# Moving corner weights and window weights of a deformable convolution kernel from SBUF to PSUM

## The chip, the cores and the metric

The kernel runs on one core of one Trainium2 chip. The metric is the time of one execution on the device, in microseconds. The program is written for five engines that run their own instruction streams and meet in semaphores: PE (TensorE, matrix products and transposes), ACT (ScalarE), DVE (VectorE), POOL (GpSimd, here only the issuer of gathers) and SP (SyncE, which issues plain DMAs).

## What is computed

Eight images of 32 channels and 80 x 80 pixels pass three deformable 3x3 convolutions in a row. Each first makes offsets with an ordinary 3x3 convolution, then samples the image at nine shifted, fractional positions per pixel with bilinear weights, and then multiplies the samples with a 32 x 288 matrix. The core of the reference is this.

```python
def modulated_deform_conv(x, offset, mask, weight):
    off = offset.reshape(Bx, KK, 2, Hx, Wx)
    py = ys - PAD + ki + off[:, :, 0]
    px = xs - PAD + kj + off[:, :, 1]
    samp = bilinear_gather(x, py, px)
    samp = samp * mask[:, None]
    return jnp.einsum('bckhw,ock->bohw', samp, weight.reshape(Co, Cx, KK))
```

The first layer (L0) has no mask and ends in a batch norm and ReLU. The second and third (C1 and C2) have a mask, which is a sigmoid of nine more channels of the offset convolution, and they form a residual block.

## The kernel before

**Tiles and pairs.** The images are worked on in four pairs (0 to 3). An image is cut into 25 tiles of 16 x 16 pixels. A tile of a layer that is sampled by gathers ("g") works in four units; a unit is 128 pixels by nine taps. For each tap of a unit POOL issues one indirect DMA (L877) that fetches the four corner pixels of 128 positions from a table in HBM into G. That is nine gathers a unit and 36 a tile. Three instructions of DVE make a unit's samples from them: `scale` (L2058) multiplies G with the corner weights, `halve` (L2065) and `sum_up` (L2072) add the four corners into SUM. G has a slot for each of the four units, and POOL waits for `sum_up` before it gathers into the slot again. PE transposes SUM into the PSUM bank RED (L1121, L1193, L1315), ACT copies RED into SAMP (L1492, L1497), and PE multiplies SAMP with the matrix (L1143, L1206, L1327) into the PSUM bank OUT.

**Dense tiles.** Where offsets are small (L0), no gather is used: the pixel's whole neighbourhood is already in SBUF, and for every tap DVE multiplies a 3 x 3 window by nine weights (`weight_window`, L2243, 128 x 288 elements) into PROD. PE sums the nine products of a group of three taps by transposing them on top of each other into RED (`reduce_beside`, L1131, or L1105 in `consume_dense`). A unit has nine such products in three groups. The nine weights W9 of a tile are made at the end of the preparation of that tile (`tents`, L1861), the corner weights W4 of a gathered tile in `place` (L1945 to L1957).

**Half strips and strips.** The middle rows of C1 are done in half strips ("c") and a part of C2 in strips ("s"). There PE makes the tap values by a product (`taps_half`, L1174; `taps_of`, L1296) into a ring of PSUM banks TAP, and DVE multiplies each with a weight (L2158; L2051) and PE reduces the products (`reduce_half`, L1184; L1305). TAP holds three banks: BTP0, BTP1 and OUT[1]. Tap number c goes to bank c % 3 and PE waits until the product of tap c - 3 has been read.

**Preparation.** For each tile or strip, PE convolves the offsets into OFFC (`convolve_halves`, L1043), ACT evacuates them (`offsets`, L1471), PE transposes them into OFFT (`turn_offsets`, L1011), and DVE makes positions and weights out of OFFT (`locate`, L1901 to L1917, and `tents`, L1846 to L1861; for gathered tiles `place` writes the indices IDX that POOL waits for), while ACT makes the mask (L1484). Every DVE step of it adds to `prep_v`, PREP = 13 in all for each preparation.

**Order.** The order on each engine is written out by hand, by one function for each kind of step, under the same name on every engine. Up to 550 us only dense tiles of pair 0 run (`consume_dense`, "d"). From 550 to 5240 us the steps of pairs 0 to 2 follow the lists `MIXED_C`: "x" is `consume_pair`, one gathered C1 tile beside one dense L0 tile of the next pair; "f" is `consume_both`, one gathered tile beside one half strip; "d" is a dense tile alone. Each of the three pairs has 12 x, 8 f and 14 d steps, and one gathered tile alone. From 5240 to 6560 us pair 3 follows with f steps and some tiles by gathers alone. From 6560 us on, C2 runs in 48 rounds (`round_`, 12 for each pair), a round being one strip of four units with half of its work beside two units of a gathered tile (18 gathers) each time, plus one gathered tile by itself for each pair.

In `consume_pair` a unit b of the gathered tile and a unit b of the dense tile go together. PE's order is: turn the sums of the gathered unit, convolve or project, and then reduce the three groups of the dense unit. The preparation of the next gathered tile is convolved at b = 0, that of the next dense tile at b = 2.

**PSUM.** There are eight banks of 2 KB for each partition: BTP0, BTP1, OFFC, OFFT, RED0, RED1, OUT0, OUT1. The main path projects into OUT0 only.

Of the kernel before, what the change touches and what calls it, by code (L numbers as in the profile page):

```python
# [9 lines left out]
PAIRS = 4  # L10
# [9 lines left out]
CORNERS = 4  # L20
# [50 lines left out]
def build_program(nc, x, w_off, b_off, w_dcn, par, ident_d, base_y_d, base_x_d, bbase_d, out):  # L71
# [10 lines left out]
    with ctx:  # L82
# [16 lines left out]
        W4 = sb("W4", [128, 2, IDXS, CORNERS])  # L99
# [12 lines left out]
        WEIGHTS = [W4[:, 0], W4[:, 1], SIDE3[:, 4 * IDXS:8 * IDXS].rearrange("p (n s) -> p n s", s=CORNERS)]  # L112
# [18 lines left out]
        W9 = arena(1620, 648).rearrange("p (q n s) -> p q n s", q=2, n=IDXS)  # L131
# [74 lines left out]
        OFFC = ps("OFFC", [128, 512])  # L206
        OFFT = ps("OFFT", [128, 512])
# [3 lines left out]
        TAP = BTP + [OUT[1]]  # L211

# [701 lines left out]
        def _(pe):  # L914
            class on:
# [101 lines left out]
                def convolve_within(seg, t, q, n, md):  # L1017
                    pe.wait_ge(seg.z.off_evac, n)
                    on.convolve_halves(seg, t, q, n, md)
# [31 lines left out]

                def turn_within(seg, t, q, n, md, masks):
                    if masks is None:
                        pe.wait_ge(seg.z.prep_v, PREP * n)
                    elif seg.kind == "s":
                        pe.wait_ge(seg.z.mask_ready, masks)
                    else:
                        pe.wait_ge(seg.z.prep_v, PREP * (n - 1) + 1)
                    on.turn_offsets(seg, t, q, n, md)

                def turn_after_tile(seg, t, q, n, md, tile_prep):
                    pe.wait_ge(main.prep_v, PREP * (n - 1) + 2)
                    pe.wait_ge(main.mask_ready, tile_prep[4] + 1)
                    on.turn_offsets(seg, t, q, n, md)
# [82 lines left out]
                def consume_pair(step, dense):  # L1147
                    for b in range(UNITS):
# [5 lines left out]
                        if b == 1:  # L1154
                            on.turn_offsets(*step.prep)
                        if dense.prep and b == 2:
                            on.convolve_within(*dense.prep)
                        on.reduce_beside(dense, b)
                        if dense.prep and b == 3:
                            on.turn_after_tile(*dense.prep, step.prep)  # L1160
                    on.project_pair(step, dense, UNITS - 1)

                def taps_half(half, im, gr):
# [4 lines left out]
                    for j in range(TPG):  # L1168
                        k = TPG * gr + j
                        c = 18 * h + 9 * im + k  # L1170
                        if c >= TAPB:
                            pe.wait_ge(weighted1, c + 1 - TAPB)
                        row = strip_row(seg, t // 2) + t % 2 * 2 + k // 3 - 1 - BELOW1 - r0
                        nc.tensor.matmul(TAP[c % TAPB][:, 0:TAPW1], TX1[p][im][:, k, :],  # L1174
# [36 lines left out]
                def consume_both(step, half):  # L1211
# [23 lines left out]
                    if half.prep:  # L1235
                        on.convolve_within(*half.prep)
# [6 lines left out]
                    if half.prep:  # L1243
                        on.turn_after_tile(*half.prep, step.prep)
# [87 lines left out]
                def round_(now, before, sprep, gprep, closes):  # L1332
# [5 lines left out]
                    with pe.Fori(0, 1):  # L1338
                        for b in range(UNITS):
# [5 lines left out]
                            if sprep and b == 1:  # L1345
                                on.turn_within(*sprep, masks)
                            if gprep and b == 3:
                                on.turn_within(*gprep, masks)
                            on.taps_of(now, b, 1)
                            on.reduce(now, b, 0)  # L1350
                            if sprep and b == 0:
                                on.convolve_within(*sprep)
                            if gprep and b == 2:
                                on.convolve_within(*gprep)
# [32 lines left out]
        def _(act):  # L1387
            class on:
# [304 lines left out]
        def _(dve):  # L1693
# [12 lines left out]
            class on:  # L1706
# [135 lines left out]
                def tents(k, seg, t, q, n, md):  # L1842
# [505 lines left out]
```

## Time and profile before

| what | value |
|---|---|
| median of three executions | 9948.4 us (9929.6 to 9985.1) |
| the profiled execution | 9949.2 us, span 9947.4 us |
| PE busy | 6863.3 us, 69% |
| DVE busy | 4838.8 us, 49% |
| ACT busy | 2210.3 us, 22% |
| POOL busy | 4911.6 us, 49% |
| gathers | 4752, 36 for each of 132 tiles |
| stage 0 to 550 us | DVE 439.5 us, POOL 14.1 us busy |
| stage 550 to 5240 us | PE 2930.5, DVE 2292.2, POOL 2273.6 us busy |
| stage 5240 to 6560 us | PE 877.8, DVE 469.1, POOL 726.2 us busy |
| stage 6560 to 9947 us | PE 2593.6, DVE 1638.0, POOL 1897.7 us busy |

In the rows below, a time is in microseconds unless ns stands beside it. "L877" is line 877 of the kernel. An arrow points from what is read to what is written. In a row of the timeline the start stands first, then the time from the first to the last instruction of the row, then the engine, the line, the operation, the tiles and how many instructions the row holds. The bracket says how long the engine sat idle before them and what ended that: an engine and a line, "issue" if nothing was waited for that the profile shows, or "remote" if it can't name the engine.

### The profile page before, as it was taken

To read this page: it belongs to the slowest core of one execution; us is meant where nothing else is said; L and a number is where in the kernel's file an instruction comes from. 1 tells how busy PE (TensorE), PEld (TensorE's weight loads), DVE (VectorE), ACT (ScalarE), POOL (GpSimd) and SP (SyncE) were. 2 spreads that over 40 slices of the span, in tenths; PEclk is the share of its full clock that TensorE was granted. 3 is DMA by queue.
4 is the path that set the end of the run, shared out by engine and by line. 5 is a ranking of instruction groups with operands and counts; after the bars stand their busy time and mean duration, and the time that the engine had idled before them with its cause. 6 is when DMAs were issued, how large, how long until landed. Compare 5 with 4: busy or idle time off the path is not lost. (4 is left out here: it accounts for less than half of the span.)

```text
span 9947.4 us, 125383 instructions
## 1 busy us (share of the span) xinstructions
PE 6863.3 (69%) x47333; PEld 5195.5 (52%) x47333; DVE 4838.8 (49%) x11336; ACT 2210.3 (22%) x3376; POOL 4911.6 (49%) x4765
## 2 busy tenths in 40 slices
PE   7946656656666664665765677768868876786876
PEld 7834445535555543544543444456646655564655
DVE  7844445535455543544553333445535544453544
ACT  1211111111111121111111112223323332332332
POOL 0044454445555535454445555545555555555655
PEclk9967777767777776777776777778878887887887
DMA  4322222222222212222221111122222222222222
GB/s 133 100 72 63 63 61 72 69 81 67 67 67 65 72 53 65 61 65 62 72 59 54 52 51 50 53 65 68 64 53 75 68 59 65 61 64 52 69 57 56
DMA packets 364107, 653.44 MB, mean 66 GB/s; under 512 B 112009, under 2 KB 270745, under 8 KB 355609
## 3 DMA queue, kind: packets, MB, share of 16 engines
q0 software_dynamic: 152064, 311.73, 12.2%
q1 hardware_dynamic: 211480, 333.92, 10.9%
q8 instruction: 388, 6.36, 0.3%
q14 instruction: 175, 1.43, 0.0%
HBM read 599.16 MB, written 46.15 MB: 65 GB/s over the span
## 5 line engine op out<-in xcount | busy, mean ns | idle before, releaser
L877 POOL DMA_INDIRECT G<-table,IDX x4752 | 4897.5, 1031 | 4989.0 <-DVE SUM L2072 3063.0
L2243 DVE TENSOR_TENSOR ARENA<-ARENA 128x288 f32<-128x288 f32 x3744 | 1437.7, 450 | 800.5 <-remote 507.1
L1043 PE MATMUL OFFC<-PAD,ARENA 128*54 128x128 f32 (+1 forms) x10944 | 969.1, 325 | 317.9 <-issue 273.0
L1296 PE MATMUL BTP<-PAD,ARENA 80*128 x2304 | 845.4, 492 | 396.1 <-issue 216.0
L1043 PEld LDWEIGHTS OFFC<-PAD,ARENA 128*54 128x54 f32 (+1 forms) x10944 | 784.6, 149 | 528.4 <-issue 472.3
L1105 PE MATMUL RED<-IDENT,ARENA 128*96 128x128 f32 x7344 | 931.7, 289 | 80.9 <-DVE ARENA L2243 67.7
L1105 PEld LDWEIGHTS RED<-IDENT,ARENA 128*96 128x96 f32 x7344 | 863.0, 134 | 141.7 <-issue 130.5
L1497 ACT ACTIVATE SAMP<-RED 96x384 f32<-96x384 f32 x688 | 333.7, 487 | 2472.3 <-remote 805.1
L1492 ACT ACTIVATE SAMP<-RED 96x384 f32<-96x384 f32 x528 | 256.9, 487 | 2808.7 <-remote 1947.7
L1296 PEld LDWEIGHTS BTP<-PAD,ARENA 80*128 80x128 f32 x2304 | 441.1, 214 | 561.8 <-issue 485.0
L1174 PE MATMUL BTP<-X 80*128 80x480 f32 x960 | 544.7, 692 | 213.5 <-ACT X L1441 113.1
L2158 DVE TENSOR_TENSOR ARENA<-BTP,X 128x480 f32<-128x480 f32 x336 | 219.4, 653 | 962.4 <-remote 471.9
L1305 PE MATMUL RED<-IDENT,ARENA 128*96 128x128 f32 x3840 | 572.9, 303 | 164.7 <-issue 86.2
L1143 PE MATMUL OUT<-SAMP,WDCN 96*32 96x128 f32 x1728 | 217.9, 349 | 669.6 <-issue 494.7
L1305 PEld LDWEIGHTS RED<-IDENT,ARENA 128*96 128x96 f32 x3840 | 473.3, 139 | 283.8 <-issue 129.9
L2058 DVE TENSOR_TENSOR G<-G,W 128x1152 f32<-128x1152 f32 x460 | 620.5, 1349 | 1.3
L1131 PE MATMUL RED<-IDENT,ARENA 128*96 128x128 f32 x3888 | 539.2, 297 | 89.8 <-issue 89.0
L1131 PEld LDWEIGHTS RED<-IDENT,ARENA 128*96 128x96 f32 x3888 | 468.1, 138 | 152.3 <-issue 142.7
L1143 PEld LDWEIGHTS OUT<-SAMP,WDCN 96*32 96x32 f32 x1728 | 150.4, 137 | 721.7 <-issue 512.3
L1471 ACT ACTIVATE OFFS<-OFFC,BOFF 54x128 f32<-54x128 f32 (+1 forms) x512 | 185.7, 363 | 1332.9 <-remote 535.5
L1296 PE MATMUL OUT<-PAD,ARENA 80*128 x1152 | 454.8, 479 | 12.6 <-issue 7.3
L1184 PE MATMUL RED<-IDENT,ARENA 128*96 128x128 f32 x2520 | 368.6, 299 | 75.9 <-issue 72.4
(215 smaller groups left out, 8320.2 us busy)
## 6 DMA issues: line engine op xcount, KB each, us to landing
ARENA<-wtab SPq DMA_DIRECT2D x208, 800.0 KB
G<-table,IDX POOLq DMA_INDIRECT x4752
ARENA<-xo SPq DMA_DIRECT2D x96, 720.0 KB
X<-xo SPq DMA_DIRECT2D x80, 360.0 KB
table<-TB SPq DMA_DIRECT2D x64, 384.0 KB
X<-x SPq DMA_DIRECT2D x3, 3200.0 KB, 17.9
out<-X SPq DMA_DIRECT2D x20, 320.0 KB
wtab<-TB SPq DMA_DIRECT2D x16, 384.0 KB
```

What stands on the lines that cost most here:

```text
L877: pool.indirect_dma_start(G[:, b, k, :], None, tables[seg.table], bass.IndirectOffsetOnAxis(ap=IDX[:, q, b * TAPS + k:b * TAPS + k + 1], a ...
L1043: last = nc.tensor.matmul(out_, WOFF[s][:, k, cols], in_, start=(k == 0), stop=(k == TAPS - 1 and not strip))
L1105: last = nc.tensor.matmul(RED[b % 2][0:TPG * C, gr * 128:(gr + 1) * 128], PROD[gr][:, sft, :], IDENT[:, :], start=(sft == 0), stop=(sft == ...
L1131: last = nc.tensor.matmul(RED[1][0:TPG * C, gr * 128:(gr + 1) * 128], PROD[gr][:, sft, :], IDENT[:, :], start=(sft == 0), stop=(sft == 8), ...
L1143: last = nc.tensor.matmul(out_slot(now.seg, now.po)[at:at + C, b // 2 * 128:(b // 2 + 1) * 128], WDCN[:, now.seg.s, gr, :], SAMP[:, x, gr, ...
L1174: nc.tensor.matmul(TAP[c % TAPB][:, 0:TAPW1], TX1[p][im][:, k, :], XT1[p][:, im, row:row + WY1, :].rearrange("p w c -> p (w c)"), start=Tr ...
L1184: last = nc.tensor.matmul(RED[1][0:TPG * C, gr * 128:(gr + 1) * 128], PRODS1[half.seg.p][at % 2][:, w, :], IDENT[:, :], start=(w == 0), st ...
L1296: nc.tensor.matmul(TAP[c % TAPB][:, 0:TAPW], TXB[tt][:, im, k, :], XT[:, bass.ds(bases[k] + (im * H + row) * C, TAPW)], start=True, stop=T ...
L1305: last = nc.tensor.matmul(RED[1][0:TPG * C, gr * 128:(gr + 1) * 128], PRODS[gr][:, w, :], IDENT[:, :], start=(w == 0), stop=(w == WY - 1), ...
L1497: nc.scalar.activation(SAMP[:, x], RED[x][0:TPG * C, 0:GROUPS * 128].rearrange("p (g n) -> p g n", g=GROUPS), ACT.Copy).then_inc(z.samp_re ...
L2058: nc.vector.tensor_tensor(out=slots, in0=slots, in1=WEIGHTS[q][:, b * TAPS:(b + 1) * TAPS, :].rearrange("p k s -> p (k s)").unsqueeze(2).t ...
L2243: last = nc.vector.tensor_tensor(out=PROD[gr][:, :, j * C:(j + 1) * C].rearrange("p (dy dx) c -> p dy dx c", dy=3), in0=win[:, gr:gr + 3, ...
```

## The change

The corner weights of gathered tiles leave SBUF for a PSUM bank of their own, WPS, with three slots of 144 columns. The nine weights of dense tiles (two buffers of 36 x 9 columns) go to PSUM as well, in four parts of 162 columns: three in OUT[1], one behind the corner weights in WPS. They are now written by two instructions, one for each half of the tile. WPS gets its bank since OFFC and OFFT now share one, OFF. As OUT[1] is taken, the half strips of pairs 0 to 2 use a ring of two tap banks; pair 3 keeps three, as C2 does.

As OFFC and OFFT share a bank, two waits of PE move from the transposition (`turn_within`, `turn_after_tile`) to the convolution before it (`convolve_within`, `convolve_after_tile`). In `consume_pair` PE reduces the dense unit b = 2 ahead of the convolution for the next dense tile, and ACT's `offsets` for it stands behind both samples of b = 2.

```diff
-        W4 = sb("W4", [128, 2, IDXS, CORNERS])
-        WEIGHTS = [W4[:, 0], W4[:, 1], SIDE3[:, 4 * IDXS:8 * IDXS].rearrange("p (n s) -> p n s", s=CORNERS)]
-        W9 = arena(1620, 648).rearrange("p (q n s) -> p q n s", q=2, n=IDXS)
-        OFFC = ps("OFFC", [128, 512])
-        OFFT = ps("OFFT", [128, 512])
+        OFF = ps("OFF", [128, 512])
+        OFFC, OFFT = OFF[:, 0:256], OFF[:, 256:512]
+        WPS = ps("WPS", [128, 512])
+        WEIGHTS = [WPS[:, i * IDXS * CORNERS:(i + 1) * IDXS * CORNERS].rearrange("p (n s) -> p n s", s=CORNERS) for i in range(GBUF)]
         TAP = BTP + [OUT[1]]
+        TAPS1 = {p: TAP if p == PAIRS - 1 else BTP for p in C1_ROWS}
+        W9 = [[weights9(OUT[1], 0, 18), weights9(OUT[1], 162, 18)], [weights9(OUT[1], 324, 18), weights9(WPS, 288, 18)]]
...
-                def convolve_within(seg, t, q, n, md):
-                    pe.wait_ge(seg.z.off_evac, n)
+                def convolve_after_tile(seg, t, q, n, md, tile_prep):
+                    pe.wait_ge(main.prep_v, PREP * (n - 1) + 2)
+                    pe.wait_ge(main.mask_ready, tile_prep[4] + 1)
+                    on.convolve_halves(seg, t, q, n, md)
+
+                def convolve_within(seg, t, q, n, md, masks, after_strip):
+                    if seg.kind == "s":
+                        pe.wait_ge(main.prep_v, PREP * (n - 1) + 2)
+                        pe.wait_ge(main.mask_ready, masks)
+                    elif after_strip:
+                        pe.wait_ge(main.prep_v, PREP * (n - 1) + 1)
+                    else:
+                        pe.wait_ge(main.prep_v, PREP * n)
                     on.convolve_halves(seg, t, q, n, md)
...
-                def turn_within(seg, t, q, n, md, masks):
-                    if masks is None:
-                        pe.wait_ge(seg.z.prep_v, PREP * n)
-                    elif seg.kind == "s":
-                        pe.wait_ge(seg.z.mask_ready, masks)
-                    else:
-                        pe.wait_ge(seg.z.prep_v, PREP * (n - 1) + 1)
-                    on.turn_offsets(seg, t, q, n, md)
-
-                def turn_after_tile(seg, t, q, n, md, tile_prep):
-                    pe.wait_ge(main.prep_v, PREP * (n - 1) + 2)
-                    pe.wait_ge(main.mask_ready, tile_prep[4] + 1)
-                    on.turn_offsets(seg, t, q, n, md)
...
+                        on.reduce_beside(dense, b)
                         if dense.prep and b == 2:
-                            on.convolve_within(*dense.prep)
-                        on.reduce_beside(dense, b)
+                            on.convolve_after_tile(*dense.prep, step.prep)
                         if dense.prep and b == 3:
-                            on.turn_after_tile(*dense.prep, step.prep)
+                            on.turn_offsets(*dense.prep)
...
-                        if c >= TAPB:
-                            pe.wait_ge(weighted1, c + 1 - TAPB)
+                        if c >= len(TAPS1[p]):
+                            pe.wait_ge(weighted1, c + 1 - len(TAPS1[p]))
...
+                        act.wait_ge(prod_used, step.wg + 3 * b + 3 + GROUPS)
+                        on.sample(step.v + 2 * b + 2, 1)
                         if dense.prep and b == 2:
                             on.offsets(*dense.prep)
-                        act.wait_ge(prod_used, step.wg + 3 * b + 3 + GROUPS)
-                        on.sample(step.v + 2 * b + 2, 1)
...
-                        nc.vector.tensor_tensor(out=W9[:, q].rearrange("p n (dy dx) -> p n dy dx", dy=3),
-                                                in0=SIDES[:, :, 0, :].unsqueeze(3).to_broadcast([128, IDXS, 3, 3]),
-                                                in1=SIDES[:, :, 1, :].unsqueeze(2).to_broadcast([128, IDXS, 3, 3]),
-                                                op=ALU.mult).then_inc(prep_v, PREP - 7)
+                        for tt in range(2):
+                            n1 = slice(2 * TAPS * tt, 2 * TAPS * (tt + 1))
+                            last = nc.vector.tensor_tensor(out=W9[q][tt].rearrange("p n (dy dx) -> p n dy dx", dy=3),
+                                                           in0=SIDES[:, n1, 0, :].unsqueeze(3).to_broadcast([128, 2 * TAPS, 3, 3]),
+                                                           in1=SIDES[:, n1, 1, :].unsqueeze(2).to_broadcast([128, 2 * TAPS, 3, 3]),
+                                                           op=ALU.mult)
+                        last.then_inc(prep_v, PREP - 7)
```

The same replacements of the two turn functions stand in `consume_both` and `round_`, and `TAPS1` stands in the product of L2158 too.

## Rows read from the trace of the kernel before

**Rows 1.** The page's head: span, and each engine's busy time.

```profile
span 9947.4 us, 125383 instructions
PE 6863.3 (69%) x47333; PEld 5195.5 (52%) x47333; DVE 4838.8 (49%) x11336; ACT 2210.3 (22%) x3376; POOL 4911.6 (49%) x4765
```

**Rows 2.** Waits: engine, tile, line <- what ended them: total, times, longest us.

```profile
POOL G L877 <- DVE SUM L2072: 3063.0, 249, 68.3
ACT SAMP L1492 <- remote: 1947.7, 198, 29.8
```

**Rows 3.** The page's costliest groups: count | busy us, mean ns | idle before.

```profile
L877 POOL DMA_INDIRECT G<-table,IDX x4752 | 4897.5, 1031 | 4989.0 <-DVE SUM L2072 3063.0
L2243 DVE TENSOR_TENSOR ARENA<-ARENA 128x288 f32<-128x288 f32 x3744 | 1437.7, 450 | 800.5 <-remote 507.1
...
L2058 DVE TENSOR_TENSOR G<-G,W 128x1152 f32<-128x1152 f32 x460 | 620.5, 1349 | 1.3
```

**Rows 4.** Two source lines: duration ns min/median/max, then first and last start.

```profile
L877 POOL DMA_INDIRECT G<-table,IDX x4752: 938/945/3349, 553.6 to 9928.9; - x198
...
L1861 DVE TENSOR_TENSOR ARENA<-SIDES x104: 496/497/567, 61.8 to 5104.8; 128x324 f32<-128x324 f32 x104
```

**Rows 5.** Timeline of POOL, a half round of C2, 7511 to 7541 us.

```profile
7511.86 0.94 POOL L877 DMA_INDIRECT G<-table,IDX  x1 [10.96 <-DVE SUM L2072]
...
7524.62 1.96 POOL L877 DMA_INDIRECT G<-table,IDX  x1 [0.30 <-issue]
...
7540.88 0.95 POOL L877 DMA_INDIRECT G<-table,IDX  x1 [4.30 <-DVE SUM L2072]
```

**Rows 6.** Timeline of POOL, another half round of C2, 7691 to 7725 us.

```profile
7691.69 0.94 POOL L877 DMA_INDIRECT G<-table,IDX  x1 [5.09 <-DVE SUM L2072]
...
7705.69 0.96 POOL L877 DMA_INDIRECT G<-table,IDX  x1 [0.30 <-issue]
...
7724.62 0.94 POOL L877 DMA_INDIRECT G<-table,IDX  x1 [9.01 <-DVE SUM L2072]
```

**Rows 7.** Timeline of DVE and PE in the same two half rounds.

```profile
7524.42 1.35 DVE L2058 TENSOR_TENSOR G<-G,SIDES 128x1152 f32<-128x1152 f32 x1
...
7528.52 2.25 PE L1043 MATMUL OFFC<-PAD,ARENA 128*54 128x128 f32 x35
...
7704.46 1.37 DVE L2058 TENSOR_TENSOR G<-G,SIDES 128x1152 f32<-128x1152 f32 x1
...
7709.93 2.02 PE L1305 MATMUL RED<-IDENT,ARENA 128*96 128x128 f32 x10 [3.77 <-issue]
```

**Rows 8.** Timeline of POOL, steps of `consume_pair`: pair 0, then pair 1.

```profile
1155.06 1.13 POOL L877 DMA_INDIRECT G<-table,IDX  x1 [29.60 <-DVE SUM L2072]
...
1227.55 1.87 POOL L877 DMA_INDIRECT G<-table,IDX  x1 [24.52 <-DVE SUM L2072]
...
2984.77 1.14 POOL L877 DMA_INDIRECT G<-table,IDX  x1 [21.22 <-DVE SUM L2072]
...
2990.98 3.35 POOL L877 DMA_INDIRECT G<-table,IDX  x1 [0.30 <-issue]
...
3054.77 1.85 POOL L877 DMA_INDIRECT G<-table,IDX  x1 [19.06 <-DVE SUM L2072]
```

**Rows 9.** Timeline of PE and DVE in a step of `consume_pair`.

```profile
2999.76 3.66 PE L1043 MATMUL OFFC<-PAD,ARENA 128*36 128x128 f32 x34
...
3005.86 1.20 DVE L2243 TENSOR_TENSOR ARENA<-ARENA 128x288 f32<-128x288 f32 x3 [1.90 <-PE RED L1131]
```

**Rows 10.** Timeline of DVE and PE in a step of `consume_both`.

```profile
3061.87 0.65 DVE L2158 TENSOR_TENSOR ARENA<-BTP,X 128x480 f32<-128x480 f32 x1
...
3062.04 0.97 PE L1174 MATMUL OUT<-X 80*128 80x480 f32 x2
...
3071.82 0.27 PE L1043 MATMUL OFFC<-PAD,ARENA 128*54 128x128 f32 x1 [0.20 <-issue]
```

**Rows 11.** Timeline of DVE, an operation with one operand in PSUM.

```profile
7519.70 0.49 DVE L2051 TENSOR_TENSOR PAD<-OUT,PAD 128x320 f32<-128x320 f32 x1
```

More of the change, by code:

```diff
@@ L211, in build_program, with weights9 @@
         TAP = BTP + [OUT[1]]
+        TAPS1 = {p: TAP if p == PAIRS - 1 else BTP for p in C1_ROWS}
+        def weights9(bank, at, taps):
+            return bank[:, at:at + 9 * taps].rearrange("p (n s) -> p n s", s=9)
+        W9 = [[weights9(OUT[1], 0, 18), weights9(OUT[1], 162, 18)], [weights9(OUT[1], 324, 18), weights9(WPS, 288, 18)]]
         x_first = [sem(f"x_first{c}") for c in range(CHUNKS)]
@@ L1170, in taps_half @@
                         c = 18 * h + 9 * im + k
-                        if c >= TAPB:
-                            pe.wait_ge(weighted1, c + 1 - TAPB)
+                        if c >= len(TAPS1[p]):
+                            pe.wait_ge(weighted1, c + 1 - len(TAPS1[p]))
                         row = strip_row(seg, t // 2) + t % 2 * 2 + k // 3 - 1 - BELOW1 - r0
-                        nc.tensor.matmul(TAP[c % TAPB][:, 0:TAPW1], TX1[p][im][:, k, :],
+                        nc.tensor.matmul(TAPS1[p][c % len(TAPS1[p])][:, 0:TAPW1], TX1[p][im][:, k, :],
                                          XT1[p][:, im, row:row + WY1, :].rearrange("p w c -> p (w c)"),
@@ L1235, in consume_both @@
                     if half.prep:
-                        on.convolve_within(*half.prep)
+                        on.convolve_after_tile(*half.prep, step.prep)
                     on.taps_half(half, 1, 2)
@@ L1243, in consume_both @@
                     if half.prep:
-                        on.turn_after_tile(*half.prep, step.prep)
+                        on.turn_offsets(*half.prep)
                     on.project_units(step, tiles[3:4], 7)
@@ L1345, in round_ @@
                             if sprep and b == 1:
-                                on.turn_within(*sprep, masks)
+                                on.turn_offsets(*sprep)
                             if gprep and b == 3:
-                                on.turn_within(*gprep, masks)
+                                on.turn_offsets(*gprep)
                             on.taps_of(now, b, 1)
@@ L1351, in round_ @@
                             if sprep and b == 0:
-                                on.convolve_within(*sprep)
+                                on.convolve_within(*sprep, masks, False)
                             if gprep and b == 2:
-                                on.convolve_within(*gprep)
+                                on.convolve_within(*gprep, masks, sprep is not None)
                             on.taps_of(now, b, 2)
@@ L2159, in weight_half @@
                         out=PRODS1[p][(6 * half.i + at) % 2][:, :, j * C:(j + 1) * C],
-                        in0=TAP[c % TAPB][:, 0:TAPW1].rearrange("p (w c) -> p w c", w=WY1),
+                        in0=TAPS1[p][c % len(TAPS1[p])][:, 0:TAPW1].rearrange("p (w c) -> p w c", w=WY1),
                         in1=TY1[p][:, (half.t % 2 * 2 + im) * TAPS + k, :].unsqueeze(2).to_broadcast([128, WY1, C]),
@@ L2241, in weight_window @@
                     for j in range(TPG):
-                        w9 = W9[:, step.q, b * TAPS + TPG * gr + j, :].rearrange("p (dy dx) -> p dy dx", dy=3)
+                        w9 = W9[step.q][b // 2][:, b % 2 * TAPS + TPG * gr + j, :].rearrange("p (dy dx) -> p dy dx", dy=3)
                         last = nc.vector.tensor_tensor(
```

## Prediction

> **What bounds the kernel now.** First the page's head [rows 1]: no engine is full. PE is busy for 69% of the span, DVE and POOL for 49% each, so the time lies in waits between them. Then the waits [rows 2]: POOL waits 3063 us for `sum_up` (L2072), that is for a slot of G to come free, and ACT waits 1948 us at L1492 for PE's results in RED ("remote": the profile can't name the matmul). POOL alone is not the bound: a tile's gathers come in one burst and then it idles. I therefore read how a burst and the work beside it set the next burst, in the timeline.
>
> Two things are seen there. The first: POOL's gather issue is 945 ns in the median, yet the mean of 4752 is 1031 ns [rows 3, 4]. The difference, 4897.5 - 4752 x 0.945 = 407 us, is issues held back. They are held beside DVE instructions that read two SBUF operands: the issue at 7524.62 took 1.96 us, and `scale` (L2058) had begun at 7524.42 [rows 5, 7]; when `scale` began at 7704.46, just behind the start of an issue, the issue at 7705.69 took 0.96 [rows 6, 7]. DVE itself pays nothing. The change takes one SBUF operand out of L2058 and L2243 (528 and 3744 instructions), so most of the 407 us of holds will go.
>
> The second: late in a burst PE slows down without waiting for anything shown. These two stretches of C2 are the same half round, with the same instructions, and differ first in that one held issue. With the hold, PE ran its 35 offset matmuls at 7528.52 in 2.25 us, and the next burst began at 7540.88, 29.0 us behind the start of this one [rows 5, 7]. Without it, PE sat 3.77 us ahead of L1305 at 7709.93, and the next burst began after 32.9 us (7691.69 to 7724.62) [rows 6, 7]. So a hold pauses the gathers, and what PE would lose to a denser burst seems to be worth more than the pause. Why PE slows I can't see in the trace; that it is the gathers' density is my reading.
>
> **The changes, one by one.** The sum is made against the profiled run, 9949.2 us (span 9947.4), which is within 1 us of the median of the three, 9948.4.
>
> (a) Weights to PSUM, the holds in C2. About 36 of the 96 half rounds have the pattern of [rows 5], counted in the timeline; each would get the interval of [rows 6]: 36 x 3.9 = +140 us. Bounds: nothing, if the hold in these two stretches only went along with something else; and 96 x 3.9 = +375 if every half round moved so.
>
> (b) The same in steps that pair a gathered with a dense tile (`consume_pair`, 36 of them). In pair 1 an issue is held for 3.35 us (2990.98), while DVE is in `locate`, and the step is 70.0 us long (2984.77 to 3054.77); in pair 0, with that issue not held, 72.5 (1155.06 to 1227.55) [rows 8]. `locate` itself stays in SBUF, so the hold that differs there stays; but the other holds, about 3 us a burst, go. If each us of pause were worth what it is in that pair, 2.5 us for 2.3, it would be 3 us a step; if the shorter burst were what counts, -3. I take +1.5, as the sign is that of both comparisons but the last part of the step waits for the burst anyway: 36 x 1.5 = +54, bounds -108 and +108. Steps that pair a gathered tile with a half strip (L2058 and two PSUM products) get nothing from me, bounds -1.5 and +2 for 24: -36 and +48.
>
> (c) The order in `consume_pair`: `reduce_beside` at b = 2 now goes ahead of the convolution for the dense tile's preparation. Today DVE waits there 1.90 us for PE's L1131 at 3005.86, which stands behind 34 offset matmuls of 3.66 us (2999.76) [rows 9], and then 0.26 and 0.25 in its neighbours. ACT gets these sums earlier by the same. 36 x 2.4 = -87 us; bounds 0 (the burst ends the step) and 36 x 3.66 = -132. The offsets themselves come later by some 3 us, hidden: their only reader is the preparation at the end of the step, where the evacuation now stands one `sample` later. The waits moved from `turn_offsets` to the convolution (`prep_v`, `mask_ready`) protect the shared bank OFF; at their new place PE has already waited for sums that DVE made behind the same preparation, so I cost them at nothing. If that cover were gone, the convolution and every matmul queued behind it on PE, the next group's sums first, would wait for DVE to come past its `scale`, 1.35 us [rows 3]: 36 steps with a dense tile and 24 with a half strip, 81 us. One bank for OFFC and OFFT: nothing more.
>
> (d) Two tap banks. In each of the 24 half strips of pairs 0 to 2 there are six groups of three taps. The third tap of a group no longer has a bank of its own and waits for the first product: PE issued it at 3062.04, while DVE ran the first product from 3061.87 for 0.65 us, so it would start at 3062.5, 0.5 us late, and the `reduce_half` behind it on PE too [rows 10]. Four of the six groups lie ahead of the stretch in which PE creeps (from 3071.82 in this step, single matmuls with 1.15 us between them, same group): 24 x 4 x 0.5 = +48 us. Bounds 0 and 24 x 6 x 0.7 = +100.
>
> (e) W9 in PSUM. An operand in PSUM: L2051 with one, 320 elements, took 0.49 us; L1861 with none, 324 elements, 0.497 [rows 4, 11]. So 3744 products cost the same. The nine weights are written by two instructions instead of one: at most 0.497 us more for each of 104 tiles, at least a tenth (most of it is elements, not their number): +10 us, bounds 5 and 52, nearly all on DVE beside waits except in the dense stage at the start.
>
> The Trainium skill speaks against (e): "VectorE: DVE Perf Modes", The TRN2 errata, gives a PSUM operand a fixed 120 cycles against 58. As an estimate from that page this would add 62 cycles of 0.96 GHz, 65 ns, to each of the 4272 moved operations, some 275 us of DVE; the rows at 0.49 and 0.497 us don't show it, and the sum goes by the rows.
>
> Sum: 140 + 54 + 0 - 87 + 48 + 10 = +165, so 9949 + 165 = 10,114; I say 10,110.
>
> **Rivals.**
> Faster: the holds are simply lost time. A burst is what ends most steps (G's slots come free behind it), so a shorter burst is a shorter step. Against the 407 us, if half of it lies on the path: -204 - 87 + 48 + 10 = -233, that is 9,716; with a quarter, 9,820; with all of it 9,513. For it: POOL waits for nothing but free slots, and those are freed by sums that follow the gathers' landing. Against it: the two pairs of stretches above, where the longer burst had the shorter step. It decides if PE's slow stretch begins no earlier than today when the holds are gone. I put it at 9,800.
> The Trainium skill, "SBUF — State Buffer", Who interferes with whom, states that a DVE instruction with two SBUF inputs contends with a GpSimd one that reads SBUF, and one with a single SBUF input does not; by this rule the rival's first step holds, and the row at 7524.62 (1.96 us) agrees. It also says that PE never waits on anyone; what PE does ahead of 7709.93 [rows 7] doesn't bear that out.
>
> Much slower: the density effect reaches every step (a to its upper bound, b to +108, +48 for half strips), with (c) worth nothing as the later part of the step is bound by the burst: 375 + 108 + 48 + 48 + 10 = +589, 10,540; half of it, 10,240. It decides if PE's waits of the kind "issue" grow in all stages.
>
> Nothing happens: burst end plus PE's recovery stays where it is with or without holds, and (c) and (d) cancel: 9949 - 87 + 48 + 10 = 9,920 with (c) in full, 9,990 with it at 0. Speaking for it: in [rows 8] the two lengths differ by only 2.5 of 70 us.
>
> The change not doing what it says: DVE's operands from PSUM still hold POOL. Then (a) and (b) fall away, and the time is again 9,920 to 9,990.
>
> **How the numbers follow.** Forecast's own mechanism, 10,010 to 10,230: 0.42. Much slower, above 10,230: 0.13. Faster rival: 0.32, most of it in 9,720 to 9,900. No change in effect, by either way: 0.13. A measurement of this kernel tells some 0.5% (50 us) from no change. Slower by more: 0.42 + 0.13 + a little of the last = 0.56; faster: 0.32; within: 0.12. The range must hold 8 in 10: it runs from 9,750 (leaving out a third of the faster rival) to 10,310 (leaving out half of the much slower one). The likeliest case's own range is 10,010 to 10,230.
>
> **What the profile after would show.** POOL's L877 mean falls from 1031 to below 960 ns: the holds are gone (if not, the last rival). In C2, intervals between bursts of 18 gathers at 33 us instead of 29: (a) is right; at 28 or below, the faster rival. DVE's waits for L1131 gone: (c). PE waiting for DVE's L2158 ahead of L1174, in more places than now: (d). L2243 at 450 ns: (e). I would be wrong above all if PE's slow stretch isn't caused by the gathers' density: then (a) and (b) lose their sign, and the forecast goes to the faster rival.

## The result and the profile after

The changed kernel takes 10,377 us in the median (10,349 to 10,408) against 9957 us for the kernel before on the same chip: a ratio of 1.042, 95% interval 1.040 to 1.044. My 10,110 had the sign and missed the size; the time lies above my range.

One thing must be said before any two numbers are compared. The kernel before takes 9957 and 9928 us on two chips and 10,361 to 10,406 on three others. The ratio of the changed kernel is 1.042 on one of the first kind (medians 9957 and 10,377) and 1.014 and 1.016 on two of the second (10,391 and 10,539; 10,361 and 10,526). So every ratio below is taken on one chip, and where traces are compared, it says whether they share one.

The page of the kernel after, first its head, then its costliest groups (busy us, mean ns | idle before, what ended it). They answer to [rows 1] and [rows 3].

```profile
span 10349.5 us, 125469 instructions
...
PE 6979.0 (67%) x47333; PEld 5235.0 (51%) x47333; DVE 4829.3 (47%) x11440; ACT 2203.0 (21%) x3376; POOL 4548.2 (44%) x4765
...
L882 POOL DMA_INDIRECT G<-table,IDX x4752 | 4534.1, 954 | 5739.8 <-DVE SUM L2077 3844.8
L2248 DVE TENSOR_TENSOR ARENA<-ARENA,OUT 128x288 f32<-128x288 f32 x2808 | 1063.0, 446 | 799.3 <-remote 706.1
...
L2063 DVE TENSOR_TENSOR G<-G,WPS 128x1152 f32<-128x1152 f32 x528 | 709.9, 1344 | 1.3
```

Nearly all holds are gone: a gather issue takes 954 ns in the mean instead of 1031 (at a median of 945, some 43 us of holds are left of 407), and POOL is busy for 363 us less. DVE pays nothing for its operands in PSUM (446 against 450 ns, 1344 against 1349). Yet the span is 402 us longer, and POOL waits for free slots of G for 3845 us instead of 3063.

Where the time went is read from when the first gather of each tile starts. The stages are gathers 1 to 2232 (the 62 tiles of pairs 0 to 2), the next 18 tiles (pair 3, with its neighbour), and the 52 tiles of C2.

| stage | before, us | after, us | difference |
|---|---|---|---|
| up to the first gather | 553.6 | 554.4 | +1 |
| pairs 0 to 2 | 4760 | 5162 | +402 |
| pair 3 | 1163 | 1216 | +52 |
| C2 | 3470 | 3417 | -53 |

So the loss lies in pairs 0 to 2. The 36 pair steps ("x") take 85.1 us in the mean where they took 76.2, which is 321 of the 402 us; 23 steps with a half strip lose 3.4 us each, 77 in all. And C2, where I had put most of the loss, gained. This is the second x step of a repetition of `MIXED_C` in pair 2, in the timelines of POOL, PE and DVE. First before:

```profile
4142.48 1.14 POOL L877 DMA_INDIRECT G<-table,IDX  x1 [28.00 <-DVE SUM L2072]
...
4145.39 1.71 POOL L877 DMA_INDIRECT G<-table,IDX  x1 [0.30 <-issue]
...
4159.99 1.33 POOL L877 DMA_INDIRECT G<-table,IDX  x1 [0.31 <-issue]
...
4161.17 3.15 PE L1131 MATMUL RED<-IDENT,ARENA 128*96 128x128 f32 x27
4164.16 0.49 PE L1121 MATMUL RED<-IDENT,SUM 128*96 128x128 f32 x3
4186.43 1.92 PE L1143 MATMUL OUT<-SAMP,WDCN 96*32 96x128 f32 x12 [21.78 <-issue]
...
4167.64 1.20 DVE L2243 TENSOR_TENSOR ARENA<-ARENA 128x288 f32<-128x288 f32 x3 [5.85 <-remote]
4173.97 1.20 DVE L2243 TENSOR_TENSOR ARENA<-ARENA 128x288 f32<-128x288 f32 x3 [5.13 <-remote]
4185.89 1.20 DVE L2243 TENSOR_TENSOR ARENA<-ARENA 128x288 f32<-128x288 f32 x3 [10.73 <-remote]
```

and the corresponding step after:

```profile
4440.00 0.94 POOL L882 DMA_INDIRECT G<-table,IDX  x1 [29.28 <-DVE SUM L2077]
...
4461.23 0.94 POOL L882 DMA_INDIRECT G<-table,IDX  x1 [0.30 <-issue]
4473.54 0.94 POOL L882 DMA_INDIRECT G<-table,IDX  x1 [11.37 <-DVE SUM L2077]
...
4494.80 0.94 POOL L882 DMA_INDIRECT G<-table,IDX  x1 [0.30 <-issue]
4521.89 0.95 POOL L882 DMA_INDIRECT G<-table,IDX  x1 [26.15 <-DVE SUM L2077]
...
4445.10 0.53 PE L1123 MATMUL RED<-IDENT,SUM 128*96 128x128 f32 x3
4465.96 1.92 PE L1145 MATMUL OUT<-SAMP,WDCN 96*32 96x128 f32 x12 [20.32 <-ACT SAMP L1494]
...
4482.04 0.27 PE L1059 MATMUL OFF<-PAD,ARENA 128*36 128x128 f32 x1 [1.06 <-issue]
4482.75 0.27 PE L1123 MATMUL RED<-IDENT,SUM 128*96 128x128 f32 x1 [0.44 <-issue]
4484.18 0.27 PE L1123 MATMUL RED<-IDENT,SUM 128*96 128x128 f32 x1 [1.16 <-issue]
...
4449.95 1.18 DVE L2248 TENSOR_TENSOR ARENA<-ARENA,OUT 128x288 f32<-128x288 f32 x3 [4.45 <-remote]
4457.01 1.18 DVE L2248 TENSOR_TENSOR ARENA<-ARENA,OUT 128x288 f32<-128x288 f32 x3 [5.87 <-remote]
4465.42 1.18 DVE L2248 TENSOR_TENSOR ARENA<-ARENA,OUT 128x288 f32<-128x288 f32 x3 [7.23 <-remote]
```

PE's "creeping" shows in two ways: as single matmuls 0.7 or 1.4 us apart (4482.04, 4482.75, 4484.18), and as results that come long after the profile's modelled end of the matmul, so that DVE waits for each group. Before, the burst began at 4142.5, with held issues among its first thirteen (1.71 and 1.33 us above), and PE went on for 22 us, but for one pause of 3.27 us ahead of 4155.97, before it crept (DVE waits for the groups of the sums one by one: 5.85, 5.13, 10.73 us). By then two of the four dense units were through and the third was issued. After, PE creeps 5 us into the burst, in unit 0 of the dense tile: DVE waits 4.45, 5.87 and 7.23 us for single groups of nine matmuls, ACT has nothing, and the `sum_up` of unit 2, which stands behind them on DVE, can't free its slots. POOL issues 18 gathers, waits 11.37 us for it and issues the other 18, and in these PE creeps once more, again after five. One burst of 36 has become two of 18, each with its own slow stretch. In the trace of before, pairs 0 to 2 have 40 bursts of 36, 20 of 27, 20 of 9 and 4 of 18; after, 3 of 36, 109 of 18 and 18 of 9 (a burst ends where POOL idles over 1.5 us).

C2 has the same change of bursts with the other sign. This view is the waits of POOL in the stretch of C2, before and after:

```profile
POOL G L877 <- DVE SUM L2072: 984.1, 126, 68.3
```

```profile
POOL G L882 <- DVE SUM L2077: 1073.3, 191, 66.0
```

Its bursts were mostly of 18 (76 of them) and are now of 9 (186). A burst of 9 lasts 11 us and is over soon after PE begins to creep. Half rounds of 29 us went mostly to 31 (I had said 33), but 21 of the 35 that took 35 us and more (of 103) went to 30 to 33 as well; 13 of that length are left.

### The profile page after: what moved, and what is told of

Its sections match the earlier page's. It is cut to its first block and busy times, and to the rows that moved or that the text cites. A ratio compares the mean times of both kernels' runs of the same rounds, so it can differ in the third digit from the quotient of the medians.

```text
span 10349.5 us, 125469 instructions
## 1 busy us (share of the span) xinstructions
PE 6979.0 (67%) x47333; PEld 5235.0 (51%) x47333; DVE 4829.3 (47%) x11440; ACT 2203.0 (21%) x3376; POOL 4548.2 (44%) x4765
## 3 DMA queue, kind: packets, MB, share of 16 engines
q14 instruction: 175, 1.43, 0.0%
## 5 line engine op out<-in xcount | busy, mean ns | idle before, releaser
L882 POOL DMA_INDIRECT G<-table,IDX x4752 | 4534.1, 954 | 5739.8 <-DVE SUM L2077 3844.8
L2248 DVE TENSOR_TENSOR ARENA<-ARENA,OUT 128x288 f32<-128x288 f32 x2808 | 1063.0, 446 | 799.3 <-remote 706.1
L1176 PE MATMUL BTP<-X 80*128 80x480 f32 x1248 | 735.8, 710 | 451.0 <-DVE ARENA L2163 157.6
L1059 PE MATMUL OFF<-PAD,ARENA 128*54 128x128 f32 (+1 forms) x10944 | 845.0, 300 | 215.2 <-issue 193.2
L1145 PE MATMUL OUT<-SAMP,WDCN 96*32 96x128 f32 x1728 | 294.5, 343 | 932.2 <-issue 495.8
L1059 PEld LDWEIGHTS OFF<-PAD,ARENA 128*54 128x54 f32 (+1 forms) x10944 | 698.2, 136 | 363.8 <-issue 338.9
L2063 DVE TENSOR_TENSOR G<-G,WPS 128x1152 f32<-128x1152 f32 x528 | 709.9, 1344 | 1.3
L2163 DVE TENSOR_TENSOR ARENA<-BTP,X 128x480 f32<-128x480 f32 x408 | 266.7, 654 | 937.1 <-remote 535.4
L1176 PEld LDWEIGHTS BTP<-X 80*128 80x128 f32 x1248 | 243.8, 223 | 729.1 <-issue 266.5
L1473 ACT ACTIVATE OFFS<-OFF,BOFF 54x128 f32<-54x128 f32 (+1 forms) x512 | 185.7, 363 | 1605.3 <-remote 1177.7
```

The lines of the kernel that those rows point to most:

```text
L882: pool.indirect_dma_start(G[:, b, k, :], None, tables[seg.table], bass.IndirectOffsetOnAxis(ap=IDX[:, q, b * TAPS + k:b * TAPS + k + 1], a ...
L1059: last = nc.tensor.matmul(out_, WOFF[s][:, k, cols], in_, start=(k == 0), stop=(k == TAPS - 1 and not strip))
L1145: last = nc.tensor.matmul(out_slot(now.seg, now.po)[at:at + C, b // 2 * 128:(b // 2 + 1) * 128], WDCN[:, now.seg.s, gr, :], SAMP[:, x, gr, ...
L1176: nc.tensor.matmul(TAPS1[p][c % len(TAPS1[p])][:, 0:TAPW1], TX1[p][im][:, k, :], XT1[p][:, im, row:row + WY1, :].rearrange("p w c -> p (w ...
L2063: nc.vector.tensor_tensor(out=slots, in0=slots, in1=WEIGHTS[q][:, b * TAPS:(b + 1) * TAPS, :].rearrange("p k s -> p (k s)").unsqueeze(2).t ...
L2248: last = nc.vector.tensor_tensor(out=PROD[gr][:, :, j * C:(j + 1) * C].rearrange("p (dy dx) c -> p dy dx c", dy=3), in0=win[:, gr:gr + 3, ...
```

## Experiments

**Theory A**: the gathers' density is what makes PE creep; the holds thinned them in pairs 0 to 2. **Theory B**: the order in `consume_pair` and the moved waits cost the time. **Theory C**: the length of a burst is what counts. The first three runs share a chip (the second kind) with c1_before, c1_after, e5_w4_sbuf and e4_paused_b. The times of a stage are read from one trace each; the code of C2 is the same in e9 and e10 on one chip, and there they differ by 47 us, so less than some 50 us in a stage says little.

**e1_both_sbuf**: both weights in SBUF again, all else as changed.

```diff
+        W4 = sb("W4", [128, 2, IDXS, CORNERS])
...
-        WEIGHTS = [WPS[:, i * IDXS * CORNERS:(i + 1) * IDXS * CORNERS]...]
+        WEIGHTS = [W4[:, 0], W4[:, 1], SIDE3[:, 4 * IDXS:8 * IDXS]...]
-        W9 = [[weights9(OUT[1], 0, 18), weights9(OUT[1], 162, 18)], [weights9(OUT[1], 324, 18), weights9(WPS, 288, 18)]]
+        W9 = [[weights9(ARENA, 1620 + 324 * q + 162 * i, 18) for i in range(2)] for q in range(2)]
```

> The changed kernel with both sets of weights in SBUF again (W9 in its old place, still written by two instructions; W4 and the third slot in SIDES); shared bank OFF, two tap banks and the new order in consume_pair stay. Theory A (the loss comes from the missing holds: gathers that run at 1.25 us each make PE slow from the fifth gather on instead of from the 17th): gather mean back to 1.03 us, x steps back from 85 and 82 us to about 75 and 72, so about 420 - 340 = 80 us over the kernel before, 10,000 to 10,070; what is left is the tap banks. Theory B (the loss comes from the order and the moved waits): x steps stay at 85 and 82, time 10,330 to 10,400.

Measured: 10,371 us, ratio 1.000 (0.998 to 1.002) to the kernel before on that chip, which takes 10,371 there. The changed kernel takes 10,539 there (c1_after, below), so 168 us come back with the weights' place; in pairs 0 to 2 it is 325 (table below).

**e2_both_sbuf_taps3**: the same, with `TAPS1 = {p: TAP for p in C1_ROWS}`.

> As the run before, and the half strips of pairs 0 to 2 have three tap banks again; of the change only the shared bank OFF with its moved waits, the order in consume_pair and the second W9 write are left. Theory A: at or a little under the kernel before, 9,870 to 9,970. Theory B: 10,250 to 10,400. The difference to the run before is the price of two tap banks: 50 us by my sum, 120 if the 5 us more in each of 24 steps with a half strip are all theirs.

Measured: 10,303 us, 0.9945 (0.992 to 0.997). The absolute times I expected were those of the first chip; the ratios are what can be read. What is left of the change (the shared bank, the moved waits, the order) is here a little faster than the kernel before, so theory B falls. Two tap banks cost 68 us in the medians, 92 in the stage of pairs 0 to 2.

**e3_w9_sbuf**: only W9 in SBUF again.

> Only the window weights W9 are in SBUF again, so weight_window reads two SBUF operands and holds gathers a little; the corner weights stay in PSUM. Theory A: most of the holds in x steps came from scale (1.35 us each, up to 1.1 us of hold) and fewer from weight_window, so some of the loss comes back: x steps at 76 to 82 us, 10,100 to 10,300. Theory B: no change from the changed kernel, 10,330 to 10,400.

Measured: 10,283 us, 0.993 (0.991 to 0.995): 256 us less than the changed kernel, for theory A and against B.

**c1_before** and **c1_after**: both kernels for their traces on this chip.

> The kernel before, for its trace on the same chip as the three runs that follow: the times of one and the same kernel differ between chips (9957 us on one, 10371 on another), so traces are compared on one chip only. Expected where the chip is like the first: x steps of pair 0 at 76 and 72 us; where it is like the other: the same x steps, and a C2 of 3650 us in place of 3470.

> The changed kernel on the same chip. Theory A (without holds gathers run at 1.25 us each and PE slows from the fifth on): x steps at 85 and 82 us whatever the chip. If the chips differ in what the holds cost in C2, it is 4% slower than the kernel before on a chip where that takes 9957 us, and level with it where that takes 10371.

Measured: 10,406 and 10,539 us; 1.001 (0.998 to 1.003) and 1.014 (1.010 to 1.019). The guess that it would be level with the kernel before here wasn't met.

**e5_w4_sbuf**: only the corner weights in SBUF again.

> The changed kernel with only the corner weights in SBUF again: scale reads two SBUF operands and holds gathers; the window weights stay in PSUM. Theory A: about 330 of the 407 us of holds come back; x steps fall most of the way, to 75 to 80 us, and gain 150 to 250 us over the changed kernel in the stage of pairs 0 to 2; C2 goes back to that of the kernel before. Theory B (the holds don't matter, the order does): as the changed kernel.

Measured: 10,471 us, 1.007 (1.005 to 1.010). This completes a square; all on one chip:

| weights | gathers, us from one to the next, pairs 0 to 2 | pairs 0 to 2, us | C2, us |
|---|---|---|---|
| both in SBUF (e1) | 1.344 | 4931 | 3689 |
| corner in PSUM (e3) | 1.294 | 5016 | 3474 |
| window in PSUM (e5) | 1.320 | 4999 | 3733 |
| both in PSUM (c1_after) | 1.257 | 5255 | 3482 |
| kernel before (c1_before) | 1.343 | 4903 | 3648 |

In pairs 0 to 2 the one costs 86 us, the other 68, both together 325, so they are no sum: as long as either holds some gathers, the stage is mostly spared. And in C2 only the corner weights act, and their move to PSUM is a gain of 215 us (e1 to e3) and 251 us (e5 to c1_after) on this chip.

**e4_paused_b** is the direct test: a memset and a drain on POOL behind each gather. (Its first form, e4_paused, had the memset alone and gave no time.)

```diff
                         ).then_inc(z.gathered[b], 16)
+                        nc.gpsimd.memset(PAUSE[:, 0:64], 0.0)
+                        pool.drain()
```

> The changed kernel with a memset of 64 columns and a drain on POOL behind each gather issue, 0.2 to 0.5 us more for each of 4752. Theory A (density): PE's slow stretch starts later or vanishes; x steps fall from 85 and 82 us to under 80, and the kernel is faster than the changed one by 100 us or more. Theory C (a burst is lost time by its length alone): bursts of 36 are 7 to 18 us longer, the kernel is slower than the changed one by 200 us or more.

Measured: 16,846 us, 1.62. The drain waits for much more than I took it for. The timeline of POOL:

```profile
3012.56 0.95 POOL L883 DMA_INDIRECT G<-table,IDX  x1 [2.21 <-issue]
3013.51 0.17 POOL L887 MEMSET PAUSE<- 128x64 f32 x1
3015.94 0.95 POOL L883 DMA_INDIRECT G<-table,IDX  x1 [2.26 <-issue]
```

and the two leading waits:

```profile
POOL G L883 <- issue: 11454.0, 4752, 511.7
DVE G L2066 <- DMA G<-table,IDX: 10027.8, 511, 28.0
```

At some 3.3 us from issue to issue the gathers are the bound, and DVE's scale waits 10,028 us for them, where it waited 1.3 us in the kernel before [rows 3]. So theory A's time isn't met, and theory C's "200 us or more" is passed for a reason that C didn't have. What the run does show is PE. Counting the stretches in which PE's semaphores come over 1.5 us (and under 30) after the modelled end of its matmuls, there are 13 us of them here and some 3900 us in c1_after. So gathers 3.3 us apart don't make PE creep.

The same count says something else too: the kernel before creeps no less.

| late stretches, us | whole kernel | pairs 0 to 2 | C2 |
|---|---|---|---|
| before, first chip | 3970 | 2070 | 1320 |
| after, first chip | 3900 | 2210 | 1110 |
| c1_before | 4430 | 2220 | 1600 |
| c1_after | 3880 | 2160 | 1130 |
| e3 (corner in PSUM) | 4020 | 2330 | 1110 |
| e8 (below) | 4050 | 1990 | 1570 |

In pairs 0 to 2 on one chip, c1_after is 352 us longer than c1_before with no more creeping. So the loss there isn't that PE creeps longer. What the traces show is that it begins earlier, ahead of the work that frees POOL's slots, and that the burst breaks in two with an idle POOL between. C2's gain does go with less creeping.

**e7_waits4** and **e8_waits12**: satisfied waits in place of the memset, `for _ in range(4): pool.wait_ge(zeroed, 1)` behind each gather, and the same with 12. A third chip, on which the kernel before takes 10,397.

> The changed kernel with four satisfied waits on POOL behind each gather issue; they touch no memory. I expect 0.1 to 0.2 us more for each of 4752 issues (cadence 1.35 to 1.45 instead of 1.25 us). Theory A (density): PE's slow stretches shrink, the steps of pairs 0 to 2 get shorter than in the changed kernel though bursts are longer, 100 to 300 us less in that stage. Theory C (burst length): longer by up to 0.2 x 2268 = 450 us in that stage.

> As e7_waits4 with twelve waits, 0.3 to 0.6 us more for each issue. Theory A: PE no longer slows at all (as with the drain, where the cadence was 3.3 us), but the bursts begin to end the steps: pairs 0 to 2 between the changed kernel and 200 us under it. Theory C: longer by 700 to 1300 us in pairs 0 to 2.

Measured: 11,012 us (1.058, 1.052 to 1.063) and 10,441 (1.003, 1.001 to 1.006). Four waits add nothing between issues; POOL in e7_waits4:

```profile
3000.37 0.94 POOL L883 DMA_INDIRECT G<-table,IDX  x1 [0.30 <-issue]
3001.62 0.95 POOL L883 DMA_INDIRECT G<-table,IDX  x1 [0.30 <-issue]
3002.87 0.94 POOL L883 DMA_INDIRECT G<-table,IDX  x1 [0.30 <-issue]
```

With twelve, gaps come now and then, when POOL waits for nothing that is shown:

```profile
3012.33 0.94 POOL L883 DMA_INDIRECT G<-table,IDX  x1 [0.54 <-issue]
3014.99 0.95 POOL L883 DMA_INDIRECT G<-table,IDX  x1 [1.73 <-issue]
3016.26 0.94 POOL L883 DMA_INDIRECT G<-table,IDX  x1 [0.31 <-issue]
```

Pairs 0 to 2 take 4940 us in e8, at some 1.43 us from issue to issue, against 5255 in c1_after at 1.257 (on another chip of the second kind; c3_after, on a third, has 5259): the gathers got slower and the stage 315 us faster, for theory A and against C (which wanted +700). But theory A said that PE would no longer slow at all, and by the count above it creeps nearly as much as in c1_after (1990 against 2160 us). And C2 went the other way: 3770 us in e8 against 3482 in c1_after, 288 more with thinner gathers, and with more creeping (1570 against 1130), so that the whole kernel ends within 0.3% of the one before. e7 has 5447 us in pairs 0 to 2 at 1.251: 192 us more than c1_after for a density that is the same within 0.006 us, and 190 more in C2. Density alone explains neither; the added instructions on POOL cost PE as well. What they share I don't know.

e8 does answer another rival. Runs e1 to e5 move the weights, and with them two things at once: the holds, and DVE's reads of PSUM, where PE writes. In e8 DVE reads all weights from PSUM and only POOL is changed, and pairs 0 to 2 come down from 5255 to 4940 us, near the 4903 of the kernel before. So the holds are enough to explain the loss there.

**e6_c2_psum** applies what the square says: weights in SBUF for C1, the corner weights of C2 in PSUM, three tap banks, the new order.

```diff
+        def weights_of(seg):
+            return WEIGHTS_C2 if seg.tiles is REST else WEIGHTS
...
-                                            in1=WEIGHTS[q][:, b * TAPS:(b + 1) * TAPS, :]...
+                                            in1=weights[q][:, b * TAPS:(b + 1) * TAPS, :]...
```

> Both sets of weights in SBUF and three tap banks for pairs 0 to 3, as in e2_both_sbuf_taps3, but the corner weights of C2 alone in PSUM. If the holds protect PE in pairs 0 to 2 and only delay gathers in C2, the parts add up: pairs 0 to 2 at about 4840 us as in e2 (4903 in the kernel before on that chip), C2 at 3480 instead of 3650 to 3730, so 10,070 to 10,150 on that chip, 2 to 3% under the kernel before. If what C2 gains in the changed kernel comes from anything else, it stays at 10,270 to 10,330.

Measured: 10,098 us, ratio 0.972 (0.967 to 0.978), pairs 0 to 2 4863 us, C2 3468: the parts add up as I had said. It came again as **e11_c2_psum_again** on a fourth chip, beside both kernels (c3_before, c3_after) and e10's kernel (e12_old_order_again).

> The kernel before, for its trace on the chip of the three runs beside it. If that is one of the chips where it takes 10,390 us: C2 at 3650 us. If it takes 9930: 3470.

> The changed kernel. Theory A: pairs 0 to 2 longer by 350 to 390 us than in the kernel before whatever the chip, C2 shorter by 50 us where that kernel takes 9930 us and by 170 where it takes 10,390: a ratio of 1.04 or 1.015.

> The same kernel as e6_c2_psum. Where the kernel before takes 10,390 us it was at 0.972; where it takes 9930, C2 has only some 50 us to give, and the order up to 65: 0.985 to 0.995.

Measured: 10,361 us (0.999), 10,526 (1.016, 1.011 to 1.020), and 10,128 (0.977, 0.972 to 0.982). Pairs 0 to 2: 4917, 5259 and 4872 us; C2: 3689, 3469 and 3468. POOL's waits in C2, first c1_before, then e6:

```profile
POOL G L877 <- DVE SUM L2072: 1166.9, 125, 57.1
```

```profile
POOL G L888 <- DVE SUM L2083: 1147.4, 196, 57.3
```

POOL waits as long, but in 196 pieces instead of 125: the bursts of 18 have become bursts of 9 here too.

**e9_c1_waits12** (e6 with twelve waits in C1) and **e10_old_order** (e6 with the order of before in `consume_pair`) fell on a fifth chip, one of the first kind, where the kernel before takes 9928 us.

> e6_c2_psum (weights in SBUF for pairs 0 to 3, in PSUM for C2, three tap banks) with twelve satisfied waits on POOL behind each gather issue of C1 only. In e8_waits12 they took 315 us out of pairs 0 to 2 and 85 out of pair 3 against the changed kernel. Theory A (density, whatever makes the gaps): holds and gaps together thin the bursts further, 50 to 150 us less than e6 in C1, so 9,950 to 10,050 where e6 took 10,098. If the holds have already bought what there is, the gaps only make the bursts longer: 10,100 to 10,250.

> e6_c2_psum with reduce_beside behind the convolution again at b = 2, and offsets ahead of the sample, the order of the kernel before. My sum had 2.4 us for each of 36 steps: 87 us slower than e6, 10,160 to 10,200. If the burst ends the step whatever the order: no change, 10,080 to 10,120.

> The same kernel as e10_old_order, beside e11: its difference to e11 is the price of the order in consume_pair, 87 us by my sum, 0 if the burst ends the step whatever the order.

Measured: e9 9884 us (0.995, 0.991 to 0.998), e10 9930 (1.000, 0.997 to 1.003), e12 10,161 (0.980, 0.976 to 0.985). e12 against e11 prices the order: 33 us in the medians, with intervals that overlap, 52 us in the stage of pairs 0 to 2; it is worth less than my 87. It is also a case of waits that don't count: between e12 and e11, DVE's waits ahead of its window products fall from 732 to 206 us ("remote") and from 89 to 21 us (PE's sums). e9's gain over e6 wasn't measured on one chip; against e10 it takes 36 us out of pair 3, 47 out of C2, where it has no waits, and adds 24 to pairs 0 to 2, though it has the new order and e10 the old. So thinning beyond the holds brings nothing there. On a chip of the first kind e6 itself wasn't run. e10's kernel gains nothing there and 2.0% on a chip of the second kind (e12), where C2 is slow, so most of the gain belongs to such chips.

## Why the prediction was right and wrong

**The second finding, PE's creeping and its link to the gathers: right as a link.** e4 shows it by the absence of creeping, e3, e5 and e1 by the time that comes back with the holds. That the gathers' density is what does it stays in part my reading: e8 bears it out in pairs 0 to 2 (315 us) and not in C2, and e7 not at all. PE's clock is not the cause, as these windows of the step above show (us, busy PE, PEld, DVE, ACT, POOL with counts, granted clock, DMA share, GB/s):

```profile
4440.00:4444.00 4.00, 4.00 (x55) 3.82 (x52) 3.97 (x9) 0.33 (x1) 3.08 (x4) 1.00 0.13 37
4444.00:4448.00 4.00, 1.62 (x13) 1.12 (x11) 1.43 (x3) 0.72 (x2) 3.09 (x4) 1.00 0.23 59
4448.00:4452.00 4.00, 0.00 (x0) 0.00 (x0) 1.18 (x3) 0.00 (x0) 3.09 (x4) 0.85 0.22 55
4452.00:4456.00 4.00, 0.00 (x0) 0.00 (x0) 0.00 (x0) 0.00 (x0) 3.02 (x4) 0.50 0.18 49
...
4480.00:4484.00 4.00, 0.92 (x5) 0.48 (x5) 2.82 (x10) 0.00 (x0) 3.08 (x4) 1.00 0.39 73
```

PE falls from 55 matmuls to 13, and in the second burst to 5, at a granted clock of 1.00 (2.4 GHz); it is at 0.50 (1.2 GHz) only later. Nor are the DMA engines full (0.13 to 0.23, and 0.39 in the second burst), and loading code isn't it either: the queues for instructions take 0.3% of the DMA engines' time in both kernels.

**(a), +140 us in C2: wrong in sign, -53** (and -166 to -220 on chips of the second kind). The failing step was that I took the short half rounds as the ones that would move and left the long ones as they were. I read a pair of bursts with one hold between them, and asked what a burst costs; I didn't ask whether bursts would still be of 18. Now 73 of 103 take 30 to 33 us, with bursts of 9.

**(b), +54 us in x steps: right in sign, far too small; this is the term that failed.** With (c) the sum had -33 for 36 steps, and they lost 321 us; with (c) as measured, -33 to -52, (b) is some +360. My +1.5 us a step, where +10 came, was drawn from a step in which one hold was missing; the change takes nearly all of them. The step took it that the burst would stay one of 36 and only PE's late stretch would grow. In its place the creeping moved ahead of the `sum_up` that frees POOL's slots, and 40 bursts of 36 became 3. e1, e3, e5 and c1_after show that the price isn't linear: 86 and 68 us apart, 325 together. My upper bound, 108, was drawn per microsecond of hold from the same pair and inherits the fault. The "much slower" rival had a cost of density in every stage, at 10,240 to 10,540; 10,377 lies in it, but by luck: its largest term, C2 at +375, is as wrong as (a), and its sign, more of PE's waits of the kind "issue" in all stages, didn't come (273.0 us ahead of L1043, 193.2 ahead of L1059 after).

**(c), -87 us: right in sign**, 33 to 52. DVE's waits for PE's sums that the profile puts down to L1131 fell from 114.3 us in 31 places to 3.5 in one, as said, though its waits put down to "remote" rose from 507.1 to 706.1 beside them. The moved waits cost nothing that e2 (0.9945) would show.

**(d), +48 us: right, too small**, 68 to 92. The waits ahead of the taps, L1174 before and L1176 after, from the answers on these lines:

```profile
  DVE X L2158: 49.1, 47
  DVE ARENA L2158: 44.4, 68
```

```profile
  DVE ARENA L2163: 403.1, 171
  DVE X L2163: 318.2, 101
```

721 us of waits instead of 94; most lies beside other waiting, but the third tap is late for more than the 0.5 us that I took where PE creeps. In the stretch after:

```profile
4536.13 1.97 PE L1176 MATMUL BTP<-X 80*128 80x480 f32 x2 [6.24 <-DVE ARENA L2163]
...
4548.34 1.97 PE L1176 MATMUL BTP<-X 80*128 80x480 f32 x2 [4.99 <-DVE X L2163]
```

I had counted only the four groups ahead of the creeping as costly; behind its start each semaphore comes late, and with two banks PE's tap waits for DVE, which waits for a late tap.

**(e), +10 us: right in kind.** The stage without gathers is as long as before (554.4 against 553.6 us), though W9 now takes two writes of 0.33 us. The products take 446 ns. The 65 ns more for an operand in PSUM, the prediction's estimate from the Trainium skill's page "VectorE: DVE Perf Modes", The TRN2 errata, aren't there. The rule of the Trainium skill's page "SBUF — State Buffer", Who interferes with whom, held: with one SBUF input in `scale` and the window products, a gather issue takes 954 ns. Of the 119 issues that still took over 1.05 us, 90 overlap `halve` (L2070), whose two inputs lie in SBUF.

**The faster rival** had its first step right (the holds went) and was decided at the point that I named: in the step shown the creeping began earlier, after 5 us in place of 22.

**A sum in the rivals was wrong.** "Nothing happens" with (c) at 0 is 9949 + 48 + 10 = 10,007, not 9,990. It changes neither the forecast nor the range.

## What to carry to other kernels

A hold on one engine can be what protects another: before a contention is taken away, look at what the freed engine will do to those that it has been kept from, and try it stage by stage, since here the same move gained 5 to 6% in C2 on two chips (and 1.5% on another) and lost 7 to 8% in pairs 0 to 2. When a queue's pace changes, ask first in what portions its work will now come, and don't price one portion and multiply. And ask when a slowdown begins, not only how long it lasts: with as much creeping, pairs 0 to 2 took 352 us longer. And effects of two parts need not add up: 86 and 68 us alone were 325 us together.

## What the runs showed of the hardware

In the step shown, with gathers issued 1.25 us apart, PE falls to one matmul in 0.7 or 1.4 us after five of them, and comes back some 3 us after the last; at 3.3 us apart it doesn't fall (13 us of late stretches against some 3900). Four satisfied waits behind each gather leave the pace as it is (0.30 us between issues) and still cost 192 us in pairs 0 to 2; twelve thin the gathers and gain 315 us there, and cost 288 in C2. A memset and a drain behind a gather put the next issue 3.3 us after it. Chips differ: the same kernel takes 9957 us on one and 10,361 on another, half of it in C2 (3470 against 3689 us). There it goes with `scale`'s holds, since with the corner weights in PSUM C2 takes 3417 and 3469. What PE shares with POOL's gathers stays open: no run here told the descriptors' generation from their transfer, and gathers with less data weren't tried.
